# One tile of scores in PSUM, a ring of four tiles for mask and probabilities, and the tap sum in PSUM, in an attention layer on one core

## The edit

- `ps` is one tile of scores (two PSUM banks) instead of two. The scores of tile i wait until VectorE has read tile i-1. VectorE writes the masked scores to SBUF, over the mask, and ScalarE's exponentials are written over them: one ring of four tiles `tile_sb` takes the place of `mask_sb` and `prob`. A mask is loaded once the transposes of the tile four earlier are done.
- `dw`, VectorE's sum of taps, lies in the two PSUM banks that this frees. VectorE takes 15 taps there, ScalarE multiplies 10 and GpSimd adds those up. The two sums are put together by VectorE, with one more addition in `output_sum`; GpSimd's last addition of the step is gone.
- The transposes of the values go to `pt` instead of `ps`, and the output projection alternates between `ps` and `dw`.
- The slots in which VectorE does its taps, and the points at which GpSimd does other work, are set anew for 15 and 10 taps.

The changed lines, with the heads of functions among them:

```diff
-POOL_TAPS = 14
+POOL_TAPS = 10
...
-DW_AT = POOL_TAPS
...
-NPROB = 2
-NMASK = 2
+NTILE = 4
+FREE_T = NTILE
+ADDS = POOL_TAPS - 1
...
-        mask_sb = sb("mask_sb", [P, NMASK, L], fp32)
+        tile_sb = sb("tile_sb", [P, NTILE, L], fp32)
...
-        prob = sb("prob", [P, NPROB, L], fp32)
...
-        dw = sb("dw", [P, L], fp32)
...
-        ps = pb("ps", [P, 2, 2, HALF], fp32)
+        ps = pb("ps", [P, 2, HALF], fp32)
+        dw = pb("dw", [P, 2, HALF], fp32)
...
+        output_bank = lambda a: (ps if a % 4 < 2 else dw)[:, a % 2, :]
...
-        s_mask = [sem(f"s_mask{n}") for n in range(NMASK)]
+        s_mask = [sem(f"s_mask{n}") for n in range(NTILE)]
...
+        s_osum = sem("s_osum")
...
-                    sp.wait_ge(s_min, t * NQ + max(i - NMASK + 1, 0) + FREE)
-                    sp.dma_start(mask_sb[:, i % NMASK, :], mask[j * 2 + i % 2, i // 2]).then_inc(s_mask[i % NMASK], 16)
+                    sp.wait_ge(s_t, t * NQ + (i - NTILE + 1) + FREE_T)
+                    sp.dma_start(tile_sb[:, i % NTILE, :], mask[j * 2 + i % 2, i // 2]).then_inc(s_mask[i % NTILE], 16)
...
-                for k in range(1, POOL_TAPS + 1):
-                    if kind == "norm" and k == 10:
+                for k in range(1, POOL_TAPS):
+                    if kind == "norm" and k == 8:
...
-                    if kind in ("norm", "split") and k in (10, 11):
-                        g.apply(pool, b + 1, (0 if kind == "norm" else 4) + k - 10, 1 - par)
+                    if kind in ("norm", "split") and k in (8, 9):
+                        g.apply(pool, b + 1, (0 if kind == "norm" else 4) + k - 8, 1 - par)
...
-                        if k == 5 + (4 if last else 3) * n:
+                        if k == 5 + 3 * n:
...
-                    n = k if k < DW_AT else k - 1
-                    if k == DW_AT:
-                        pool.wait_ge(s_dw, t * DVE_TAPS + DVE_TAPS)
-                    else:
-                        pool.wait_ge(s_mul, t * POOL_TAPS + (n + 1))
+                    pool.wait_ge(s_mul, t * POOL_TAPS + (k + 1))
...
-                        pool.wait_ge(s_add, t * POOL_TAPS + (k - 1) + FREE)
+                        pool.wait_ge(s_add, t * ADDS + (k - 1) + FREE)
...
-                                            dw[:] if k == DW_AT else tap[:, n % 2], ALU.add).then_inc(s_add, 1)
+                                            tap[:, k % 2], ALU.add).then_inc(s_add, 1)
...
             def after(b):
...
             def value_out(p):
...
-                nc.scalar.activation(v_nat[:, 0:4], ps[:, 1, 0, :].rearrange("p (k h c) -> p k h c", k=4, h=2),
+                nc.scalar.activation(v_nat[:, 0:4], pt[:, 0, :].rearrange("p (k h c) -> p k h c", k=4, h=2),
...
             def pad(n):
...
             def step(t, b, j, jn, kind, par):
...
                 def turned_out(i):
-                    act.wait_ge(s_t, t * NQ + (i + 1) + FREE)
+                    act.wait_ge(s_t, t * NQ + (i + 1) + FREE_T)
...
-                    act.wait_ge(s_add, t * POOL_TAPS + (max(k - 2, 1) if k > 1 else 0) + FREE)
+                    act.wait_ge(s_add, t * ADDS + (max(k - 2, 1) if k > 1 else 0) + FREE)
...
-                        act.wait_ge(s_t, t * NQ + max(i - NPROB + 1, 0) + FREE)
-                        nc.scalar.activation(prob[:, i % NPROB, :], ps[:, i % 2].rearrange("p a n -> p (a n)"), ACT.Exp, scale=-1.0,
+                        nc.scalar.activation(tile_sb[:, i % NTILE, :], tile_sb[:, i % NTILE, :], ACT.Exp, scale=-1.0,
...
-                    nc.scalar.activation(out_sb[:, a % 2, :], ps[:, (a // 2) % 2, h, :],
+                    nc.scalar.activation(out_sb[:, a % 2, :], output_bank(a),
...
-                        pe.wait_ge(s_exp, p * NQ + FREE)
+                        pe.wait_ge(s_ev, p * NQ + FREE)
...
-                        mm = nc.tensor.transpose(ps[:, 1, h, k * P:(k + 1) * P],
+                        mm = nc.tensor.transpose(pt[:, h, k * P:(k + 1) * P],
...
-                    if i == 1:
-                        if first:
-                            pe.wait_ge(s_oev, b * 2 * NT + FREE_OEV)
-                        pe.wait_ge(s_vev, t * 2 + 2)
-                    if i >= 2:
-                        pe.wait_ge(s_exp, t * NQ + (i - 1) + FREE)
+                    pe.wait_ge(s_min, t * NQ + i + FREE)
...
-                            mm = nc.tensor.matmul(ps[:, i % 2, n, :], q_stack[:, h, q * P:(q + 1) * P],
+                            mm = nc.tensor.matmul(ps[:, n, :], q_stack[:, h, q * P:(q + 1) * P],
...
                 def transposes(i):
...
+                    if i == 0:
+                        pe.wait_ge(s_vev, t * 2 + 2)
...
-                                                 prob[:, i % NPROB, k * P:(k + 1) * P], ident[:])
+                                                 tile_sb[:, i % NTILE, k * P:(k + 1) * P], ident[:])
...
                 def values(g, k_first, k_stop):
...
-                            mm = nc.tensor.matmul(ps[:, m % 2, h, :], wo_sb[:, k, s, m * P:(m + 1) * P],
+                            mm = nc.tensor.matmul(output_bank(a), wo_sb[:, k, s, m * P:(m + 1) * P],
...
+                pe.wait_ge(s_min, (b * NT + NT) * NQ + FREE)
...
-                    if a == 2:
-                        pe.wait_ge(s_vev, b * 2 * NT + 2 * (NT + 1))
...
         def _(dve):
-            for free in (s_min, s_res, s_pv, s_t, s_ev, s_ota, s_att, s_exp, s_othi, s_otlo, s_add, s_rscr, *s_store):
+            for free in (s_min, s_res, s_pv, s_ev, s_ota, s_att, s_exp, s_othi, s_otlo, s_add, s_rscr, *s_store):
...
+            dve.sem_inc(s_t, FREE_T)
...
             def value_out(p):
...
-                nc.vector.tensor_copy(v_nat[:, 4:8], ps[:, 1, 1, :].rearrange("p (k h c) -> p k h c", k=4, h=2)
+                nc.vector.tensor_copy(v_nat[:, 4:8], pt[:, 1, :].rearrange("p (k h c) -> p k h c", k=4, h=2)
...
-                image = dw[:].rearrange("p (r c) -> p r c", c=SIDE)
+                image = dw[:].rearrange("p a (r c) -> p (a r) c", c=SIDE)
...
                 def taps(n):
...
-                            dve.wait_ge(s_add, t * POOL_TAPS + FREE)
+                            dve.wait_ge(s_ota, t + FREE)
+                            if first:
+                                dve.wait_ge(s_oev, b * 2 * NT + FREE_OEV)
...
                 def output_sum(p, k):
...
-                    dve.wait_ge(s_add, (p + 1) * POOL_TAPS + FREE)
-                    nc.vector.tensor_tensor(dw_all[:], attended_of(k), dw_all[:], ALU.add).then_inc(s_ota, 1)
+                    dve.wait_ge(s_dw, (p + 1) * DVE_TAPS)
+                    flat = dw[:].rearrange("p a n -> p (a n)")
+                    nc.vector.tensor_tensor(flat, attended_of(k), flat, ALU.add).then_inc(s_osum, 1)
+                    dve.wait_ge(s_osum, p + 1)
+                    dve.wait_ge(s_add, (p + 1) * ADDS + FREE)
+                    nc.vector.tensor_tensor(dw_all[:], dw_all[:], flat, ALU.add).then_inc(s_ota, 1)
...
                 def output_low(p, k):
...
-                        dve.wait_ge(s_exp, t * NQ + max(i - 1, 0) + FREE)
-                        dve.wait_ge(s_mask[i % NMASK], t * 16 * (NQ // NMASK) + 16 * (i // NMASK + 1))
+                        if i == 0:
+                            dve.wait_ge(s_exp, t * NQ + FREE)
+                        dve.wait_ge(s_mask[i % NTILE], t * 16 * (NQ // NTILE) + 16 * (i // NTILE + 1))
...
-                        nc.vector.tensor_tensor_reduce(out=ps[:, i % 2].rearrange("p a n -> p (a n)"),
-                                                       in0=ps[:, i % 2].rearrange("p a n -> p (a n)"),
-                                                       in1=mask_sb[:, i % NMASK, :], scale=-1.0, scalar=BIG, op0=ALU.add,
+                        nc.vector.tensor_tensor_reduce(out=tile_sb[:, i % NTILE, :],
+                                                       in0=ps[:].rearrange("p a n -> p (a n)"),
+                                                       in1=tile_sb[:, i % NTILE, :], scale=-1.0, scalar=BIG, op0=ALU.add,
...
-                        taps({2: 1, 3: 1, 4: 1, 5: 1, 6: 1, 9: 1, 11: 1, 14: 1, 16: 1, 17: 2}.get(i, 0))
+                        taps({2: 1, 3: 2, 4: 1, 5: 2, 6: 1, 9: 2, 11: 2, 14: 1, 16: 1, 17: 2}.get(i, 0))
...
-                        taps({2: 1, 3: 1, 4: 1, 5: 1, 6: 1, 9: 1, 13: 1, 15: 1, 16: 1, 17: 2}.get(i, 0))
+                        taps({2: 1, 3: 2, 4: 1, 5: 2, 6: 1, 9: 2, 13: 2, 15: 1, 16: 1, 17: 2}.get(i, 0))
```

## What the kernel has to compute

```python
q = x @ wq.T + bq
k = (x @ wk.T + bk) * scaling
v = x @ wv.T + bv
lepe = conv(v, lepe_w, 5x5, depthwise, padding 2) + lepe_b      # 25 taps
qr, kr = theta_shift(q), theta_shift(k)                          # 12 heads of 64
qk = einsum('bnld,bnmd->bnlm', qr, kr) + mask                    # 1024 x 1024 for each head
attn = softmax(qk, axis=-1)
out = einsum('bnlm,bnmd->bnld', attn, v) + lepe
return x_in + out @ wo.T + bo
```

## Baseline

| | before |
|---|---|
| median time | 3984.81 us |
| profiled execution, own time | 3983.83 us |
| its span in the trace | 3982.0 us |
| TensorE (PE) busy | 3784.1 us, 95% |
| VectorE (DVE) busy | 3044.6 us, 76% |
| ScalarE (ACT) busy | 2905.2 us, 73% |
| GpSimd (POOL) busy | 2335.1 us, 59% |
| DMA, mean rate | 180 GB/s |
| granted TensorE clock | 0.993 of full speed |

### One profiled run, no edit

The page is one execution under the profiler, slowest core; times in us unless marked ns, Lnnn a source line. Parts: engine busy times, 40 slices in busy tenths (PEclk is TensorE's granted clock), DMA queues, the critical chain, the costliest instruction groups (busy, mean ns, idle before and its releaser), DMA issues.

```text
span 3982.0 us, 73477 instructions
## 1 busy us (share of the span) xinstructions
PE 3784.1 (95%) x23408; PEld 2157.0 (54%) x23408; DVE 3044.6 (76%) x3445; ACT 2905.2 (73%) x3799; POOL 2335.1 (59%) x868
## 2 busy tenths in 40 slices
PE   3999999999999999999999999999999999999999
PEld 1555555555455555555545555555555555555554
DVE  4788847988489884888848888488865888668884
ACT  3787847877488884878748887588766887568884
POOL 1576636766266672767727676366744666446663
PEclk9999999999999999999999999999999999999999
DMA  7655546555555555555555554555546555465554
GB/s 280 212 184 167 176 156 205 183 178 167 177 191 186 166 174 182 179 189 172 165 186 174 181 174 150 203 187 185 166 149 202 180 182 167 150 213 184 175 169 139
DMA packets 268444, 717.26 MB, mean 180 GB/s; under 512 B 39616, under 2 KB 76736, under 8 KB 263872
## 3 DMA queue, kind: packets, MB, share of 16 engines
q1 hardware_dynamic: 254272, 687.87, 52.6%
q10 hardware_dynamic: 13824, 25.17, 1.7%
HBM read 549.55 MB, written 34.90 MB: 147 GB/s over the span
## 4 chain that ended last, share of the span: by engine, by line
PE 39%; issue 29%; POOL 18%; DVE 5%; ACT 4%; DMA 1%; SPq 1%; POOLq 0%; DVEq 0%; ACTq 0%
POOL dw_all L594 16%; PE pj L749 11%; PE pv L808 8%; PE pt L796 7%; PE ps L788 7%; PE ps L854 5%; ACT prob L683 1%; DVE dw L935 1%; POOL o_split L573 1%; DVE ps L982 1%; POOL kq_swap L559 1%; DMA mask_sb<-mask_in 1%; ACT tap L664 1%; ACT p_turned L649 1%; PE ps L761 1%
## 5 line engine op out<-in xcount | busy, mean ns | idle before, releaser
L594 POOL TENSOR_TENSOR dw_all<-dw_all,tap 128x1024 f32<-128x1024 f32 x576 | 1607.2, 2790 | 644.9 <-ACT tap L664 625.4
L749 PE MATMUL pj<-x,w_sb 128*128 128x512 f16 x5292 | 1278.8, 380 | 62.5 <-DMA w_sb<-w_scr 41.1
L982 DVE CUSTOM_DVE_ANT_0 ps<-ps,mask_sb 128x1024 f32<-128x1024 f32 x768 | 943.4, 1229 | 464.6 <-PE ps L788 240.1
L683 ACT ACTIVATE prob<-ps,neg_max 128x1024 f32<-128x1024 f32 x768 | 856.3, 1115 | 267.8 <-DVE neg_max L982 264.7
L935 DVE SCALAR_TENSOR_TENSOR dw<-v_pad,dw_cols,dw 128x1024 f32<-128x1024 f32 x480 | 986.7, 2056 | 3.1
L649 ACT ACTIVATE p_turned<-pt 128x1024 f32<-128x1024 f32 x768 | 785.9, 1023 | 207.4 <-PE pt L796 204.7
L808 PE MATMUL pv<-p_turned,v_nat 128*64 128x256 f32 x6144 | 790.0, 395 | 68.4 <-DVE o_split L960 54.5
L749 PEld LDWEIGHTS pj<-x,w_sb 128*128 128x128 f16 x5292 | 485.7, 98 | 675.3 <-issue 174.0
L796 PE MATMUL pt<-ident,prob 128*128 128x128 f32 x6144 | 801.4, 273 | 22.2 <-ACT p_turned L649 19.9
L796 PEld LDWEIGHTS pt<-ident,prob 128*128 128x128 f32 x6144 | 709.8, 141 | 195.5 <-issue 73.5
L664 ACT ACTIVATE tap<-v_pad,dw_cols 128x1024 f32<-128x1024 f32 x672 | 789.0, 1174 | 0.0
(11 more groups left out here) (83 smaller groups left out, 2396.5 us busy)
## 6 DMA issues: line engine op xcount, KB each, us to landing
mask_sb<-mask_in SPq DMA_DIRECT2D x768, 512.0 KB, 3.6
kq_swap<-kq SPq DMA_DIRECT2D x196, 256.0 KB, 2.4
w_sb<-w_scr SPq DMA_DIRECT2D x50, 768.0 KB, 4.4
x<-xt_in SPq DMA_DIRECT2D x18, 1536.0 KB, 10.0
k_hihi<-kq_swap SPq DMA_DIRECT2D x196, 128.0 KB, 2.4
k_lolo<-kq_swap SPq DMA_DIRECT2D x196, 128.0 KB, 2.4
q_stack<-kq_swap SPq DMA_DIRECT2D x196, 128.0 KB, 2.4
x_res<-xt_in SPq DMA_DIRECT2D x96, 256.0 KB, 2.9
```

The lines of the kernel that those rows point to most:

```text
L594: nc.gpsimd.tensor_tensor(dw_all[:], tap[:, 0] if k == 1 else dw_all[:], dw[:] if k == DW_AT else tap[:, n % 2], ALU.add).then_inc(s_add, 1)
L683: nc.scalar.activation(prob[:, i % NPROB, :], ps[:, i % 2].rearrange("p a n -> p (a n)"), ACT.Exp, scale=-1.0, bias=neg_max[:, i:i + 1], a ...
L749: mm = nc.tensor.matmul(pj[:], w_sb[:, n, k, s, :], g.xn[buf][:, k, m, h * HALF:(h + 1) * HALF], start=(y == 0), stop=(y == PER - 1))
L982: nc.vector.tensor_tensor_reduce(out=ps[:, i % 2].rearrange("p a n -> p (a n)"), in0=ps[:, i % 2].rearrange("p a n -> p (a n)"), in1=mask_ ...
```

## Expected

TensorE was taken to bound the kernel, with only its idle time able to change. Waits falling 50 us and 20 us added by the single tile of scores gave -30 us of 3984.8; it predicted 3953 us, range 3900 to 4015.

## Timing with the edit

Change in run time: -0.73%.

| | before | after |
|---|---|---|
| median time | 3982.76 us (4 runs) | 3951.94 us (4 runs, 3950.65 to 3956.71) |
| profiled execution, its span | 3982.0 us | 3954.9 us |
| PE busy / not busy | 3784.1 / 197.9 us | 3776.6 / 178.3 us |
| DVE busy | 3044.6 us | 2947.5 us |
| ACT busy | 2905.2 us | 2749.8 us |

The ratio of after to before is 0.9927, 95% interval 0.991 to 0.9944: the kernel is about 0.7%, or 31 us, faster. GpSimd is relieved of 820 us of work and ScalarE of 155 us, far more than the time fell. The spans differ by 27.1 us; TensorE stands still for 19.6 us less, and its busy time is 7.5 us less.

A forecast was written before the change was run, and what follows sets the result against it.

The forecast's parts named there:

- TensorE bounds the kernel, and only its idle time can change: TensorE is busy 3784.1 of 3982.0 us with unchanged work; only its 198 us of idle time can change.
- Fourteen taps at about 1.25 us, with one more addition, cost less than ten at 2.06: On VectorE, per step: ten old taps cost 20.6 us; fourteen in PSUM plus a 1.2 us addition cost 18.7.
- The ring of four ends the 143.5 us that VectorE waited for masks: VectorE's 143.5 us of waiting for masks should go with four tiles, so VectorE is on time more often.
- 40 us off the wait for the scaled outputs, 10 off the smaller waits: TensorE's 54.5 us wait for VectorE's scaled outputs loses 40 us; its smaller waits for ScalarE's copies lose 10.
- 0.3 to 0.5 us a step for the single tile of scores, 15 to 25 us: Between the scores of tiles 14 and 15 TensorE waits for VectorE's pass, adding 15 to 25 us over 48 steps.
- sum of -30 us: TensorE's waits: 50 us removed against 20 us added by the single tile of scores, of 3984.8 us.
- The bet on the sign: Whole kernel: faster by over 0.2% with chance 0.65, within 0.2% 0.10, slower 0.25.
- The strongest way to the other side: VectorE's delays behind GpSimd stop TensorE at once: 2 us a step, 96 us less 50, or 4030 us; slower 0.25.

## Afterwards

### Why the prediction was right

**The main cause.** The kernel became 31 us faster because VectorE's running sum of taps lies in PSUM, where GpSimd's work does not hold it up. With one tile of scores and the ring in place and the old split of taps, moving that sum alone from SBUF to PSUM took the kernel from 3995.7 to 3939.3 us; with the new split it took it from 4115.2 to 3952 us. With the sum left in SBUF and eight of nine of GpSimd's additions cut to 32 columns it was 4018.0 us, and every tap over 1.4 us ran beside an instruction of GpSimd. The mean tap went from 2056 to 1286 ns, and TensorE's wait for VectorE's scaled outputs from 54.5 us to none. The parts, by medians: the ring -15 us, one tile of scores +29, the sum in PSUM -56, the new split +13. Each kernel leads to the next, so these steps must add up to the whole but for rounding and the 1.3 us between two medians of the kernel before; their sizes are what the runs show.

**TensorE bounds the kernel, and only its idle time can change.** The bound held: with the sum in PSUM, the new split alone took 542 us of work off GpSimd and 187 us off ScalarE, and the time rose by 13 us. The second half was too strict. The spans differ by 27.1 us, of which 19.6 are idle time and 7.5 busy time. Behind 12 of 16 waits of some 2.8 us the granted clock fell to its lower level: 32 products took mostly 5.36 instead of 3.67 us. TensorE worked 46.1 us at that level before and 32.1 us after, which is 7.0 of the 7.5 us.

**Fourteen taps at about 1.25 us, with one more addition, cost less than ten at 2.06.** This was right: 1.286 us each, and VectorE's busy time fell by 97 us although it took four taps more. The trace before had the reason in it. The pass over the scores, with one operand in PSUM, never slowed, and a tap varied from 1270 to 3427 ns. The Trainium skill, "SBUF — State Buffer", section "Who interferes with whom", says that a VectorE instruction with two inputs in SBUF contends with a GpSimd instruction that reads SBUF, and the later one blocks. The traces agree: with both inputs in SBUF two taps beside GpSimd's additions took 6.86 us, with the sum in PSUM no tap of 672 took over 1.292 us.

**The ring of four ends the 143.5 us that VectorE waited for masks.** That wait fell to 26.2 us, so this was right in the main, but it was not what made the scaled outputs late. With the ring and two tiles of scores, and VectorE's sum in SBUF, the masks' wait was 40.4 us and TensorE still waited 48.9 of the 54.5 us for the scaled outputs; the time fell by 15 us.

**The first tap of a step** was not in the sum. It has one tensor input and no addition, and took 749 ns at its median in SBUF and 1283 ns in PSUM, 26 us of VectorE's busy time over 48 steps. The Trainium skill, "VectorE: DVE Perf Modes", section "Why PSUM operands drop a tier", says that an operand in PSUM holds float32 to the 1x rate, and these two numbers agree.

**40 us off the wait for the scaled outputs, 10 off the smaller waits.** All 54.5 us went. The waits for ScalarE's copies and the turned values fell from 60.5 us (19.9, 19.7, 13.9 and 7.0) to 25.2 us (0.8, 5.3 and 19.1). So these terms gave 90 us, not 50. Part of the second is displacement: in the kernel with the ring, one tile of scores in place of two took the transposes' wait for ScalarE from 14.1 us to none.

**0.3 to 0.5 us a step for the single tile of scores, 15 to 25 us.** This was the term that was mis-sized. The wait for the tile rose from 6.8 to 78.4 us. The prediction took one place in a step for the whole span, the last tile: VectorE's two taps (2.5 us) and its pass (1.4 us) against 2.3 us of other work of TensorE. Taken from the end of the scores these give 1.6 us, and it did not say how it came to 0.3 to 0.5. In the trace looked at the taps begin 1.1 us earlier, and the waits at this place are 7.9 us in all, about 0.2 us a step. The rest lies where it did not look. Inside the steps it is 41.4 us together, about 0.9 us a step, of which 16.6 us come behind an addition of the rotation that has both inputs in SBUF and takes 3.3 us beside GpSimd. The other 37.0 us are at the seven borders between images. Four tiles for results instead of two took away the four waits inside the pairs of images, and 21 us of time.

So the sum of -30 us met the measured -30.8 with both its sides too small: about 90 us of old waits gone, about 72 us of new ones come. That is 18 us of waits and not 30; 7.5 us are busy time, nearly all from the clock, which was not in the sum, and the rest is small idle time and the difference between the profiled executions (27.1 us apart) and the medians. (Its own sum gives 3954.8 us, where it said 3953.) The bet on the sign rested on the right mechanism; that the size fits to 1 us is luck.

**The strongest way to the other side**, that VectorE stands behind GpSimd and stops TensorE at once through the single tile, is a real mechanism. With the sum of 15 taps in SBUF it gave a scores' wait of 193.5 us and 4115 us. In the change the taps, 15 of VectorE's instructions in a step, are no longer slowed by GpSimd, and what is left of it is at least the 16.6 us behind the additions of the rotation.

### What to carry to other kernels

A running sum that VectorE adds to over and over may be better off in PSUM than in SBUF, when its other tensor input lies in SBUF and GpSimd works at the same time: compare the smallest, the median and the largest duration of the instruction, since the mean hides that it is fast alone and slow beside GpSimd. Then look at every other instruction of VectorE with two inputs in SBUF; here the additions of the rotation were left. When a change takes away a second buffer between two engines, look for the places where the consumer is late, at the borders of the outer loop first, and not only for the steady state. And judge the parts of such a change one by one: here the split of the taps, which moved the most work, was the part that by the medians cost time.

### What the runs showed of the hardware

- At the three places where the loop over pairs goes round, VectorE stood 2.9, 3.5 and 3.1 us before the change and 6.9, 6.2 and 6.3 us after it, and ScalarE 4.4 to 4.7 and 7.0 to 7.4 us, with no semaphore to wait for. What it is was not tested. With one tile of scores TensorE waits for it, 19.6 us in three waits after the change (7.30, 6.19 and 6.08 us).
- A float32 instruction of VectorE on 128x1024 elements with two tensor inputs: both in SBUF, 242 of 672 taps took over 1.4 us, up to 3.38 us, all of them beside an instruction of GpSimd; with one of the two in PSUM 396 taps ran beside GpSimd and the longest of all took 1.292 us.
- TensorE's busy time, for the same 23408 products, ranged from 3764 to 3814 us over the kernels here, with a mean granted clock from 0.997 down to 0.988. The kernel whose scores waited most (193.5 us) had the most, with 23 stretches at the lower clock and 81.7 us of work in them; the one with the fewest long waits had the least, with 3 stretches and 10.2 us. Less half of that work, the busy times lie at 3773 and 3759 us.
